# A transformer kernel: the last expert layer written out over its 16 rounds, and two stages of the first layer rebuilt

### What is the reference?

```python
x = x + tanh(g_xattn[0]) * L0_xattn(layernorm(x), ctx, ctx)   # q, k by one 128x8 weight; q-k correlation over lags,
                                                              # mean over batch and channels, 11 best lags weight rolled k
x = x + tanh(g_ffn[0]) * L0_ffn(layernorm(x))                 # 16 slots gather by attention, 16 experts, read back:
    # y = (silu(h @ W1 + b1) * silu(h @ Wg + bg)) @ W2 + b2, one expert for each slot, hidden 512
...
def L3_ffn(x):
    top1 = argmax(softmax(x @ gate_w.T))                      # 2 routed experts and a shared one
    h = relu(masked @ w1 + b1)                                # masked: the rows of one expert, zero elsewhere; hidden 512
    routed = (h @ w2 + b2).sum(over experts)
    return routed + relu(x @ sw1 + sb1) @ sw2 + sb2
x = x + tanh(g_ffn[3]) * L3_ffn(layernorm(x))
```

### What was edited?

The loads and constants of `setup` go into the block of the first attention, which computes its products turned (an eight-row result for each tile at partitions 0, 32, 64 and 96 of one bank), adds to the Gram matrix in every round, and prepares the slot queries of the next stage while the Gram matrix is in DRAM. `experts` is written out over its 16 experts with four weight buffers, the down weights on GpSimd's queue, the add of an expert behind the biases of the next, and the layer norm in quarters. `routed_ffn` no longer calls `feed_forward`: its rounds are written out, the next round's rows are turned behind hidden chunk 3 and its gate behind chunk 6, up projections run two chunks ahead across the round's end, four hidden banks take the place of three, and ScalarE normalises.

```diff
-    gates_in = k.once("loaded", 32)
     k.piece_in = [k.once(f"piece_in{q}", 32) for q in range(PIECES)]
-    with nc.Block() as block:
-        @block.sync
-        def _(sp):
-            sp.dma_start(k.gate_in[:, 0:4], row_on_all(io["g_xattn"], 4)).then_inc(gates_in.sem, 16)
-            sp.dma_start(k.gate_in[:, 4:8], row_on_all(io["g_ffn"], 4)).then_inc(gates_in.sem, 16)
-            for q in range(PIECES):
-                rows = slice(q * TILES // PIECES, (q + 1) * TILES // PIECES)
-                b = slice(q * B // PIECES, (q + 1) * B // PIECES)
-                for dst, src in ((k.c, io["ctx_1024"]), (k.x, io["x"])):
-                    sp.dma_start(dst[:, rows, :], src[b].rearrange("(t b) s d -> (b s) t d", b=2))\
-                        .then_inc(k.piece_in[q].sem, 16)
-
-        @block.scalar
-        def _(a):
-            a.wait_ge(*gates_in.now(0))
...
@@ -375,6 +343,27 @@
         with nc.Block() as block:
             @block.sync
             def _(sp):
+                sp.dma_start(k.gate_in[:, 0:4], row_on_all(io["g_xattn"], 4)).then_inc(gates_in.sem, 16)
+                sp.dma_start(k.gate_in[:, 4:8], row_on_all(io["g_ffn"], 4)).then_inc(gates_in.sem, 16)
+                sp.dma_start(wq[:, :], io["L0_xattn_Wq"]).then_inc(loaded.sem, 16)
+                sp.dma_start(bq[:, :], row_on_all(io["L0_xattn_bq"], C8)).then_inc(loaded.sem, 16)
+                sp.dma_start(wout[:, :, :], io["L0_xattn_Wout"].rearrange("(c t) d -> t c d", t=S)).then_inc(loaded.sem, 16)
+                sp.dma_start(bout[:, :], row_on_all(io["L0_xattn_bout"], D)).then_inc(loaded.sem, 16)
+                for q in range(PIECES):
+                    rows = slice(q * TILES // PIECES, (q + 1) * TILES // PIECES)
+                    b = slice(q * B // PIECES, (q + 1) * B // PIECES)
+                    for dst, src in ((k.c, io["ctx_1024"]), (k.x, io["x"])):
+                        sp.dma_start(dst[:, rows, :], src[b].rearrange("(t b) s d -> (b s) t d", b=2))\
+                            .then_inc(k.piece_in[q].sem, 16)
+                n = "L0_ffn_"
+                for dst, src in ((g_wq, "d_Wq"), (g_wk, "d_Wk"), (k.g_wv, "d_Wv"), (k.g_wo, "d_Wo")):
+                    sp.dma_start(dst[:, :], io[n + src]).then_inc(slot_loaded.sem, 16)
+                for dst, src in ((g_bq, "d_bq"), (g_bv, "d_bv")):
+                    sp.dma_start(dst[:, :], column(io[n + src]), allow_slow_non_contiguous=True)\
+                        .then_inc(slot_loaded.sem, 16)
+                sp.dma_start(g_bo[:, :], row_on_all(io[n + "d_bo"], D)).then_inc(slot_loaded.sem, 16)
+                sp.dma_start(slot[:, :], bass.AP(tensor=io[n + "slot_query"].tensor, offset=0,
+                                                 ap=[[0, NB], [D, SL], [1, D]])).then_inc(slot_loaded.sem, 16)
                 sp.wait_ge(*g_copied.now(0))
                 for n in range(2):
                     sp.dma_start(g_dram[n * S:(n + 1) * S, :], g_sb[0:S, :]).then_inc(g_out.sem, 16)
...
+                def evict(r):
+                    out = kq_banks[r % 2]
+                    a.wait_ge(*multiplied.now(r))
+                    if r >= 2:
+                        a.wait_ge(*q_scaled.now(r - 2))
+                    a.activation(rs_on_8[r % 2][:, :], out[:, 2 * P:3 * P], ACT.Identity).then_inc(rs_copied.sem, 1)
+                    a.activation(kT8[:, r, :], out[:, 0:P], ACT.Identity).then_inc(k_copied.sem, 1)
+
...
-                def natural(q):
-                    quarter = slice(16 * q, 16 * q + 16)
-                    out = kq_banks[q % 2][:, 0:256].rearrange("p (n t c) -> p n t c", n=2, t=16)
-                    bias = bq[:, :].unsqueeze(1).broadcast_to([P, 16, C8])
-                    v.wait_ge(*multiplied.now(4 * q + 3))
-                    v.wait_ge(*rstd.now(0, q + 1))
-                    v.tensor_tensor(scaled[:, :, :], out[:, 1, :, :],
-                                    rs[:, quarter].unsqueeze(2).broadcast_to([P, 16, C8]), ALU.mult)\
-                        .then_inc(nat_steps.sem, 1)
-                    v.tensor_tensor(nat["k"][:, quarter, :], out[:, 0, :, :], bias, ALU.add).then_inc(nat_ready.sem, 1)
-                    v.wait_ge(*nat_steps.now(0, q + 1))
-                    v.tensor_tensor(nat["q"][:, quarter, :], scaled[:, :, :], bias, ALU.add).then_inc(nat_ready.sem, 1)
-                    v.wait_ge(*nat_ready.now(0, 2 * q + 2))
-
...
+                def scale(r):
+                    v.wait_ge(*rs_copied.now(r))
+                    v.wait_ge(*k_copied.now(r))
+                    if r >= 2:
+                        v.wait_ge(*gram_steps.now(r - 2))
+                    v.tensor_tensor(qT8[r % 2][:, :], kq_banks[r % 2][:, P:2 * P], rs_on_8[r % 2][:, :], ALU.mult)\
+                        .then_inc(q_scaled.sem, 1)
+
...
-                v.wait_ge(*gram_steps.now(0))
+                    if r + 2 < ROUNDS:
+                        statistics(r + 2)
+                    scale(r)
...
                 def products(r):
-                    q = r // 4
-                    if r % 4 == 0 and q >= 2:
-                        pe.wait_ge(*nat_ready.now(0, 2 * q - 2))
-                        pe.wait_ge(*nat_steps.now(0, q - 1))
+                    out = kq_banks[r % 2]
+                    if r >= 2:
+                        pe.wait_ge(*k_copied.now(r - 2))
+                        pe.wait_ge(*q_scaled.now(r - 2))
                     pe.wait_ge(*c_copied.now(r))
                     for t in range(T):
-                        col = tile(r % 4, t) * C8
-                        pe.matmul(kq_banks[q % 2][:, col:col + C8], k.cT[:, tile(r, t) * P:(tile(r, t) + 1) * P], wq[:, :],
+                        part = slice(PAD * t, PAD * t + PAD)
+                        pe.matmul(out[part, 0:P], wq_pad[:, :], k.cT[:, tile(r, t) * P:(tile(r, t) + 1) * P],
                                   start=True, stop=True)
                     pe.wait_ge(*x_copied.now(r))
                     for t in range(T):
-                        col = P + tile(r % 4, t) * C8
-                        last = pe.matmul(kq_banks[q % 2][:, col:col + C8], xT[r % 2][:, t * P:(t + 1) * P], wq_c[:, :],
-                                         start=True, stop=True)
+                        part = slice(PAD * t, PAD * t + PAD)
+                        pe.matmul(out[part, P:2 * P], wq_c[:, :], xT[r % 2][:, t * P:(t + 1) * P], start=True, stop=True)
+                    pe.wait_ge(*rstd.now(r))
+                    for t in range(T):
+                        part = slice(PAD * t, PAD * t + PAD)
+                        last = pe.matmul(out[part, 2 * P:3 * P], rs[:, tile(r, t):tile(r, t) + 1].broadcast_to([P, PAD]),
+                                         k.ident[:, :], start=True, stop=True)
                     last.then_inc(multiplied.sem, 1)
 
-                def turn_naturals(q):
-                    pe.wait_ge(*nat_ready.now(0, 2 * q + 2))
-                    if q:
-                        pe.wait_ge(*gt_copied.now(0, q))
-                    for n, what in enumerate("kq"):
-                        last = pe.transpose(t_bank[:, n * P:(n + 1) * P],
-                                            nat[what][:, 16 * q:16 * q + 16, :].rearrange("p t c -> p (t c)"), k.ident[:, :])
-                    last.then_inc(gt_turned.sem, 1)
-
-                def gram(q):
-                    pe.wait_ge(*gt_copied.now(0, q + 1))
+                def gram(r):
+                    pe.wait_ge(*k_copied.now(r))
+                    pe.wait_ge(*q_scaled.now(r))
                     for b in range(2):
                         cols = slice(b * S, (b + 1) * S)
-                        last = pe.matmul(g_bank[0:S, 0:S], gt[:, 1, cols], gt[:, 0, cols],
-                                         start=(q + b == 0), stop=(q == Q4 - 1 and b == 1))
+                        last = pe.matmul(g_bank[0:S, 0:S], qT8[r % 2][:, cols], kT8[:, r, cols],
...
+                pe.wait_ge(*slot_loaded.now(0))
+                pe.transpose(t_bank[:, 0:SL], slot[0:SL, :], k.ident[0:SL, 0:SL]).then_inc(slot_pe.sem, 1)
+                pe.wait_ge(*slot_dve.now(0, 3))
+                pe.matmul(kq_banks[0][:, 0:SL], g_wq[:, :], slotT[:, :], start=True, stop=True).then_inc(slot_pe.sem, 1)
+                pe.transpose(t_bank[:, 0:P], g_wk[:, :], k.ident[:, :]).then_inc(slot_pe.sem, 1)
+                pe.wait_ge(*slot_dve.now(0, 6))
+                pe.matmul(kq_banks[1][:, 0:2 * P], wkT[:, :], q_by_head[:, :, :].rearrange("p h s -> p (h s)"),
+                          start=True, stop=True).then_inc(slot_pe.sem, 1)
+                pe.matmul(kq_banks[0][:, 0:D], bv_rep[:, :], k.g_wo[:, :], start=True, stop=True).then_inc(slot_pe.sem, 1)
+                for q in range(4):
+                    for n in range(4):
+                        last = pe.transpose(wide_banks[q][:, n * P:(n + 1) * P], kT8[:, 4 * q + n, :], k.ident[:, :])
+                    last.then_inc(nat_turned.sem, 1)
...
             def before():
```

(184 more changed lines are left out.)

438 lines of the change are left out of this document (247 added, 191 removed).

### Where does the old version spend its time?

One profiled execution on the slowest core, in us unless ns is written; L12 is line 12 of the kernel. 1 busy time (PEld: TensorE's weight loads), 2 busy tenths in 40 slices (PEclk: granted clock), 3 DMA queues, 4 the chain that ended last, 5 costly groups with the idle time before them and its releaser, 6 DMA issues. The chain is left out here.

```text
span 2448.3 us, 48363 instructions
## 1 busy us (share of the span) xinstructions
PE 1894.6 (77%) x17608; PEld 1322.3 (54%) x17608; DVE 1311.9 (54%) x2958; ACT 1034.3 (42%) x1535; POOL 454.7 (19%) x583
## 2 busy tenths in 40 slices
PE   4958756667578777768599999999347987999997
PEld 4845544555344444433355555555236884666665
DVE  1258743344388999966265565555795622222220
ACT  1126522344366666645245454544234602333332
POOL 1112100222101011023122222221353421011110
PEclk8579978799789999989699999999556978999998
DMA  5000033000100000000333323332000001000002
GB/s 140 1 8 1 1 103 113 1 0 0 24 2 1 0 0 0 1 6 0 95 79 86 85 82 81 83 83 57 3 0 7 2 5 25 0 0 0 0 0 69
DMA packets 146661, 76.03 MB, mean 31 GB/s; under 512 B 94672, under 2 KB 133345, under 8 KB 146561
## 3 DMA queue, kind: packets, MB, share of 16 engines
q1 hardware_dynamic: 145984, 74.53, 11.6%
q10 hardware_dynamic: 576, 0.14, 0.0%
HBM read 44.98 MB, written 29.65 MB: 30 GB/s over the span
## 5 line engine op out<-in xcount | busy, mean ns | idle before, releaser
L1988 PEld LDWEIGHTS l3f_out<-l3f_w,l3f_hid 128*128 128x128 f32 x1536 | 196.6, 192 | 76.5 <-issue 76.5
L1931 ACT ACTIVATE l3f_hid<-l3f_hidden,l3f_b 128x512 f32<-128x512 f32 x192 | 132.0, 688 | 216.3 <-PE l3f_hidden L1978 216.3
L1988 PE MATMUL l3f_out<-l3f_w,l3f_hid 128*128 128x128 f32 x1536 | 197.3, 275 | 0.0
L1881 DVE SCALAR_TENSOR_TENSOR all_x<-l3f_out,all_gate,all_x 128x512 f32 (+1 forms) x16 | 12.0, 750 | 295.5 <-PE l3f_out L1988 295.5
L2507 PE MATMUL l2x_ctx<-all_cT,l2x_w_k 128*128 (+1 forms) x1024 | 132.9, 284 | 1.4 <-ACT l2x_kA L2430 1.1
L1978 PE MATMUL l3f_hidden<-l3f_ze,l3f_w 128*128 128x512 f32 x256 | 131.0, 594 | 0.0
L2301 POOL TENSOR_TENSOR l2x_pos<-l2x_pos,l2x_barred 128x512 f32<-128x512 f32 x64 | 83.1, 1298 | 255.9 <-DMA l2x_pos<-score_by_offset 177.2
L2507 PEld LDWEIGHTS l2x_ctx<-all_cT,l2x_w_k 128*128 128x128 f32 x1024 | 120.7, 194 | 14.8 <-issue 12.3
L2520 PE MATMUL l2x_ctx<-l2x_w_v,l2x_cT 128*64 128x512 f32 x512 | 124.0, 605 | 2.3 <-ACT l2x_kA L2430 1.5
L2430 ACT ACTIVATE l2x_kA<-l2x_ctx 128x1024 f32<-128x1024 f32 x64 | 65.6, 1025 | 138.2 <-PE l2x_ctx L2507 138.2
L1632 ACT ACTIVATE l1x_pT<-l1x_pt 128x1024 f32<-128x1024 f32 x64 | 65.6, 1024 | 137.1 <-PE l1x_pt L1718 137.1
(11 more groups left out here) (432 smaller groups left out, 4378.0 us busy)
## 6 DMA issues: line engine op xcount, KB each, us to landing
score_by_offset<-l2x_offset_term SPq DMA_DIRECT2D x64, 380.0 KB, 2.3
l2x_pos<-score_by_offset SPq DMA_DIRECT2D x256, 64.0 KB, 2.1
l0e_w<-in_L_ffn_e_W_dram SPq DMA_DIRECT2D x32, 256.0 KB, 2.9
all_c<-in_ctx_dram SPq DMA_DIRECT2D x8, 512.0 KB, 7.3
all_x<-in_x_dram SPq DMA_DIRECT2D x8, 512.0 KB, 7.3
l0e_wg<-in_L_ffn_e_Wg_dram SPq DMA_DIRECT2D x16, 256.0 KB, 3.6
out_dram<-all_x SPq DMA_DIRECT2D x4, 1024.0 KB, 9.3
l3f_w<-in_L_ffn_w_dram SPq DMA_DIRECT2D x4, 256.0 KB
```

Of the source, the lines that this page charges most:

```text
L1931: a.activation(hid[n % HB][:, :], hidden_banks[n % HB][:, :], func, bias=b1[:, e, c:c + 1]).then_inc(activated.sem, 1)
L1988: last = pe.matmul(out_bank[p][:, t * D:(t + 1) * D], hid[o % HB][:, t * P:(t + 1) * P], w2[order[e]][:, c, :], start=(o == 0 and t == 0), ...
```

### What were the times without the change?

| what | value |
| --- | --- |
| device time, median of 2 runs | 2452.11 us (2451.95 to 2452.27) |
| the profiled execution, its own time | 2449.99 us |
| its span | 2448.3 us |
| TensorE matmul busy | 1894.6 us, 77% |
| VectorE, ScalarE, GpSimd busy | 1311.9, 1034.3, 454.7 us |
| 30 to 60 us: TensorE busy, granted clock | 25.49 us, 0.70 |
| 60 to 120 us: TensorE busy, granted clock | 57.15 us, 0.50 |
| 300 to 320 us: TensorE busy, granted clock | 6.39 us, 0.50 |
| 340 to 400 us: DMA rate | 160 to 172 GB/s |
| 2100 to 2200 us: TensorE, ScalarE busy, clock | 92.68 us, 36.47 us, 1.00 |
| wait of TensorE for the weights of the first attention | 34.3 us, once |
| wait of TensorE for the slot query at the start of the slot stage | 9.3 us, once |
| wait of VectorE for the down projection, in the experts | 23.5 us in 16 |

### What was expected?

It took TensorE to bound the first attention, a dependent chain the experts, and the gate's wait to hold up the last layer; 55 - 2 + 8 + 30 + 38 = 129 us less gave 2323, predicted as 2325 us, 2290 to 2365.

### Faster or slower?

New time over old: 0.937, so faster.

The changed kernel takes 2297.52 us, the median of two runs (2297.17 to 2297.86), against 2452.11 us: 154.6 us less, a ratio of 0.937 with a 95% interval of 0.9329 to 0.941. 2325 us had been predicted. The profiled execution's span, from its first instruction to its last, falls from 2448.3 to 2295.4 us.

The account below looks back on a forecast made before the run.

Parts of the forecast that it names:

- The first attention was to gain 55 us: First layer's attention, bound by TensorE: shorter rounds and an earlier start move its end from 117.92 to about 63, 55 us earlier.
- the start at about 10 us: First attention: rounds begin from about 10 us on instead of 34, because the setup block no longer comes first.
- the overlap of the 32-column products: First attention: products with a 32-column stationary, four side by side, overlap; elsewhere 99 ns each though one lasts 515.
- the round, put at 3.3 us: First attention: a round of four tiles estimated at 3.3 us instead of 5.02, the granted clock there being 0.50.
- Slot preparation: 2 lost, 8 won: Preparing slots inside the DRAM round trip's wait costs about 2 us there, saves about 8 at the slot stage's start.
- The experts were to gain 30 us: Experts: 3.1 us each instead of 4.71 by deferred add and four-deep loads; 25 us over 16 experts, 5 before them.
- The last layer was to gain 38 us: Last layer: 26.5 us gate wait and about 2 of other gaps go, first up projection about 10 earlier; 38 together.
- Stages that were not touched were given nothing: Stages outside the change's three places: the sum 55 - 2 + 8 + 30 + 38 = 129 holds no term for them.
- The way in which the kernel would have stayed near 2440: First-layer passes don't overlap at half clock (7.3 us a round), experts gain only their start; near 2440; within 2%: 0.04.

### Why was the prediction right: the start, the experts and the last layer held, and the first rounds came in by a clock that it did not have?

The kernel went from 2452.11 to 2297.52 us where 2325 (2290 to 2365) was predicted. **The main cause is the first attention: its Gram matrix is complete 68.8 us earlier (117.92 to 49.15), of which 45.3 us are its 16 rounds and 23.5 the start.** The rounds fell from 5.02 to 2.19 us each, and most of that, by the estimate below about 38 of the 45.3 us, is TensorE's granted clock, 0.50 before and 1.00 after.

- *The first attention was to gain 55 us.* The direction, the start at about 10 us (11.62) and the overlap of the 32-column products held: eight of these passes take 0.43 us. The step that was off is the round, put at 3.3 us with the clock left at 0.50 and measured at 2.19 with the clock at 1.00. The old kernel had rows at the other clock: from 36 to 41 us it has 1.00, and there its 16 eight-column passes and eight transposes take 2.61 us; from 43 us on it has 0.50, with TensorE recorded as busy all the while. The mean clock of 0.70 from 30 to 60 us, in the table of the kernel before, was the sign of it; the forecast named 0.50 alone. With four 128x256 products added to each old round, whose results nobody read, the clock stayed at 1.00, the round took 4.34 us in place of 5.02, and the kernel 2440.15 us against 2445.14. Doing more made it faster, so the clock and not the amount of work held it back. Of the 2.83 us saved a round the clock is then about 2.4 and the shape 0.4, an estimate from 5.02 and 2.61. The overlap itself is real: at full clock the products of a round fall from 1.70 to 0.79 us, but the Gram products, which now stand in every round, take 0.38 of that back. Which property of the new products keeps the clock up was not taken apart.
- *That part of the number was luck.* At a clock of 0.50 the new round would take about 4.2 us, an estimate (2.19 times the old round's 5.02 over 2.61), since TensorE is busy throughout it. The new shape would then have saved about 0.8 us a round, 13 us over 16, where the forecast took 27.5. The rise of the clock, which the forecast did not have, made up for that and 18 us more.
- *The clock and the busy share.* The Trainium skill, "TensorE: Matmul & The Clock Gate", section "What's actually happening", says that a hardware block sets the clock by how busy the array has been recently. That the level changes in the course of a stage is what these traces show too; which level it will be, the profile's busy time does not tell here, since TensorE is recorded as busy for 57.15 of the 60 us from 60 to 120 us, at 0.50.
- *The order counts too.* With the twelve products of a round issued tile by tile, the round takes 2.92 us and the kernel 2309.68, at the same clock of 1.00. The Trainium skill, "TensorEngine Tiling (Array Packing)", section "When to Use Tiling", gives four-fold column tiling for a stationary of 32 columns. This trace agrees in kind, with eight passes in 0.43 us where eight 128-column passes, the transposes, take 0.91. The gain hangs on neighbours in the queue writing to different column groups (32 partitions of the result each): tile by tile the 24 passes take 1.52 us instead of 0.79, and the round is 0.73 us longer.
- *The early loads are only a start.* With the loads put back into a block ahead, the kernel takes 2319.21 us, the rounds stay at 2.19 us at full clock, and the Gram matrix is copied 23.3 us later.
- *Slot preparation: 2 lost, 8 won.* It lost 1.3 and won 7.6. The slot rounds, whose code is as it was, gave 1.6 back.
- *The experts were to gain 30 us.* They gained 32.9, 6.3 at their start and 26.6 over 16 experts; an expert takes 2.86 us, set by TensorE, which is busy for 47.73 of 52 us. With the add put back behind its own down projection, and four buffers kept, an expert takes 4.21 us and the kernel 2317.18. So about 20 of the 26.6 come from the deferred add. The rest, about 7 us, was not taken apart. More than two buffers are a condition of the new order: with two, an expert takes 8.11 us and the kernel 2378.02.
- *The last layer was to gain 38 us.* It gained 41.7: 9.6 at the start and 32.1 in the rounds, of which the gate's wait for the routing was 26.5. Rounds fell from 24.51 to 22.11 us. The first round is 4 us longer than it was (25.9 from the first hidden chunk to the first add, 21.9 before): it now holds the next round's turned rows, its gate and two of its hidden chunks, 3.0 us at the later rates, and the clock of its first 4 us is 0.56, where it was 0.86. With the old last layer put back the kernel takes 2335.80 us, and the wait is 26.3 us again.
- *Stages that were not touched were given nothing.* They brought 4.9 us. 5.5 of gain are in the start of the mixing attention of the third layer (from its first column-tiled product to its first scores), 26.3 us before and 20.8 after. Its granted clock was 0.50 for most of it before and between 0.74 and 1.00 after, as these windows show, the kernel before first:

```profile
1202.00:1207.00 5.00, 3.85 (x24) 0.68 (x16) 0.00 (x0) 0.90 (x2) 0.80 (x1) 0.50 0.48 131
```

```profile
1092.00:1097.00 5.00, 3.62 (x32) 0.93 (x24) 1.79 (x6) 1.12 (x2) 1.22 (x2) 0.79 0.19 78
1097.00:1102.00 5.00, 2.97 (x32) 0.99 (x32) 0.00 (x0) 1.63 (x3) 1.16 (x1) 1.00 0.47 130
1102.00:1107.00 5.00, 3.64 (x22) 1.68 (x23) 0.00 (x0) 1.52 (x3) 1.37 (x2) 0.74 0.49 130
```

Why the same code got another clock stays open; nothing was tried on it. The kernel before moved between 2441.13 and 2451.66 us over 13 runs, so gains of this size are within its own spread.

Term by term, in us: first attention 55 forecast and 68.8 measured, slots 6 and 4.7, experts 30 and 32.9, last layer 38 and 41.7, the rest 0 and 4.9; 129 and 152.9 of the span, but for rounding. Of the 24 us missing, 13.8 are the first attention, whose rounds gained more than forecast. The way in which the kernel would have stayed near 2440, products that do not overlap at half clock, failed on both counts. Its sum had also left out the start: with rounds 37 us longer, but begun 24 us earlier, it comes near 2416.

### What carries over to other kernels?

When a stretch stands at a granted clock of 0.50 although TensorE is recorded as busy, don't carry that clock over to a version with other products: cost it at both levels from rows at each, let the range hold both, and try the clock by itself with products that nobody reads. Where VectorE waits for a product it has itself just fed, move the add behind the next item's first work, and count at once how many buffers the new order keeps in use. Issue column-tiled products so that neighbours in the queue lie in different column groups.

### What was not expected of the hardware?

- Work that nobody reads made a stretch faster: eight more passes a round took the clock from 0.50 to 1.00 and the round from 5.02 to 4.34 us.
- Twelve products of one round, the same in number and size, took 0.79 us in one order and 1.52 in another, both at full clock; the round went from 2.19 to 2.92 us.
- The clock of unchanged code differed between the two kernels' traces: the start of the mixing attention took 26.3 us with 0.50 for most of it, and 20.8 with 0.74 to 1.00.
